# Moving the second edge sort to the start of a two-layer graph network, and all four layer-0 experts beside the edge gather

**Profile.** The page is one execution under the profiler, slowest core; times in us unless marked ns, Lnnn a source line. Parts: engine busy times, 40 slices in busy tenths (PEclk is TensorE's granted clock), DMA queues, the critical chain, the costliest instruction groups (busy, mean ns, idle before and its releaser), DMA issues. The chain is left out here.

```text
span 4398.2 us, 46918 instructions
## 1 busy us (share of the span) xinstructions
PE 2258.9 (51%) x13558; PEld 1598.9 (36%) x13558; DVE 2026.3 (46%) x4992; ACT 1375.7 (31%) x3007; POOL 1330.3 (30%) x1301
## 2 busy tenths in 40 slices
PE   3677455542000002665295856444444206899996
PEld 2532324532000001533153544222222104688874
DVE  6898355771000002893564444667777463111103
ACT  2479235640000000483142112544444101122221
POOL 0000040006777773003130004665654223200014
PEclk9999676765555555898598988677777557999998
DMA  1210112001100000201200012444444221445442
GB/s 62 93 37 0 47 40 71 0 1 25 8 8 7 7 7 17 95 2 32 83 5 22 0 37 67 149 158 152 157 155 137 68 62 55 148 176 196 180 140 76
DMA packets 163776, 305.87 MB, mean 70 GB/s; under 512 B 67906, under 2 KB 127588, under 8 KB 155972
## 3 DMA queue, kind: packets, MB, share of 16 engines
q0 software_dynamic: 66656, 153.23, 12.4%
q1 hardware_dynamic: 96996, 151.33, 10.2%
HBM read 209.42 MB, written 94.71 MB: 69 GB/s over the span
## 5 line engine op out<-in xcount | busy, mean ns | idle before, releaser
L1623 POOL DMA_INDIRECT ge_near<-gat_src,s_other x512 | 526.5, 1028 | 525.1 <-POOLq L73 360.3
L2578 POOL DMA_INDIRECT he_buf<-wh_dram,he_idx x400 | 393.2, 983 | 186.9 <-issue 186.3
L987 DVE TENSOR_TENSOR XN<-s_a,row 128x2048 bf16<-128x2048 f16 x57 | 69.7, 1224 | 691.3 <-remote 515.1
L2743 DVE SCALAR_TENSOR_TENSOR he_buf<-he_buf,he_dec 128x128 f32<-128x128 f32 x750 | 231.0, 349 | 92.0 <-issue 22.1
L1200 ACT ACTIVATE s_far<-row,s_ki 128x512 f16<-128x512 f16 (+1 forms) x456 | 262.7, 665 | 21.2 <-DVE s_nsr L1036 12.7
L1131 PE MATMUL bank<-s_ob,XN 128*128 128x32 bf16 x912 | 76.2, 189 | 371.5 <-issue 328.8
L2648 ACT ACTIVATE he_buf<-he_buf,he_e 128x128 f32<-128x128 f32 x800 | 240.8, 389 | 28.2 <-issue 26.1
L1188 ACT COPY arena<-bank 128x512 f32 (+1 forms) x25 | 14.6, 585 | 729.1 <-remote 541.4
L1132 PE MATMUL bank<-s_ob,XN 128*128 128x32 bf16 x912 | 75.1, 188 | 320.4 <-issue 315.2
L2213 ACT ACTIVATE x_hT<-bank,x_w 128x256 f32<-128x256 f32 x256 | 121.2, 473 | 371.5 <-PE bank L2190 371.5
L2199 PE MATMUL bank<-x_w,x_hT 128*128 128x256 f32 x1024 | 229.4, 382 | 6.8 <-ACT x_hT L2213 6.7
(11 more groups left out here) (617 smaller groups left out, 5907.7 us busy)
## 6 DMA issues: line engine op xcount, KB each, us to landing
he_result<-he_buf SPq DMA_DIRECT2D x25, 2080.0 KB
XN<-s_a_dram SPq DMA_DIRECT2D x57, 512.0 KB
x_x<-zero SPq DMA_DIRECT2D x1, 8192.0 KB, 27.0
ge_near<-gat_src,s_other POOLq DMA_INDIRECT x512
x_xs<-x_x SPq DMA_DIRECT2D x32, 256.0 KB
x_y<-x_ys SPq DMA_DIRECT2D x32, 256.0 KB
he_buf<-wh_dram,he_idx POOLq DMA_INDIRECT x400
ge_result<-arena SPq DMA_DIRECT2D x1, 6144.0 KB
```

Of the source, the lines that this page charges most:

```text
L1623: pool.indirect_dma_start(out=G[:, c, :], out_offset=None, in_=m.gat_src, in_offset=bass.IndirectOffsetOnAxis(ap=ed.other[:, c:c + 1], axis=0)
L2578: pool.indirect_dma_start(out=buf[j][:, c, 0:HF + H], out_offset=None, in_=m.wh_dram, in_offset=bass.IndirectOffsetOnAxis(ap=idx[j][:, c:c ...
L2743: dve.scalar_tensor_tensor(v[:, c, f], prev[:, f], dec[j][:, c, h:h + 1], v[:, c, f], ALU.mult, ALU.add)
```

**Timings so far.**

- time, median of 3 (lowest to highest): 4420.14 us (4419.34 to 4421.74)
- profiled execution: its time, its span: 4400.01 us, 4398.2 us
- TensorE matmul busy: 2258.9 us (51%)
- VectorE busy: 2026.3 us (46%)
- ScalarE busy: 1375.7 us (31%)
- GpSimd busy: 1330.3 us (30%)
- mean granted TensorE clock: 0.76 of full speed

**Reference program.**

```python
xn = _layernorm(x)
x = x + L0_gnn(xn, edge_index, ...) + L0_mix(xn, ...)
x = x + L0_ffn(_layernorm(x), ..., edges0)       # the change is here
xn = _layernorm(x)
x = x + L1_gnn(xn, edge_index, ...) + L1_mix(xn, ...)
x = x + L1_ffn(_layernorm(x), ...)

def L0_ffn(x, edges0, ...):                      # 4 experts, top 2
    h = (x @ W_gat).reshape(M, HEADS, NUM_EXPERTS)
    e = leaky_relu(a_src[src] + a_dst[dst], 0.2)
    alpha = segment_softmax(e, dst)
    agg = segment_sum(h[src] * alpha[:, :, None], dst) + b_gat
    scores = layernorm(agg).reshape(M, HEADS, NUM_EXPERTS).mean(1)
    topk_s, topk_i = top_k(scores, 2);  w = softmax(topk_s)
    for ei in range(4):
        g = where(topk_i == ei, w, 0.0).sum(-1)
        out = out + g[..., None] * (gelu(x @ W1[ei] + b1[ei]) @ W2[ei] + b2[ei])
```

**Patch.** The second sort moves to the start, right behind the first, with a table of its own. Behind layer 0's second layer norm one block now holds the spread of the logits, the gather (behind the spread's stores on GpSimd) and all four experts. VectorE instead of ScalarE takes an expert's result out of PSUM, adds its bias and writes it to one buffer; three of the four results are stored to DRAM chunk by chunk, and loaded back while the carry rows are made. The merge has no expert beside it, and behind the gates a new function adds the four results to x. All four experts' weights are loaded in that block, ahead of the spread's clearing store on the same queue.

```diff
+                sort_edges(m, ed1, io["key1"], io["other1"], io["line1"])   # behind the first sort
...
-        sort_edges(m, next_edges, *next_lists, beside, arena)
...
-        spread_logits(m, "gs", ed, spread, m.gat_dst, dst_logits, beside_spread)
+            with nc.Block() as block:
+                @block.sync
+                def _(sp):
+                    s.bounds(sp)
+                    ex.load(sp)
+                    s.sync(sp)
+                    ex.store(sp)
+                @block.gpsimd
+                def _(pool):
+                    pool.wait_ge(logits_ready, 1)
+                    s.gpsimd(pool)
+                    for t in range(nb):
+                        if t >= 2:
+                            pool.wait_ge(rows[t % 2], 16 * BC * (t // 2))
+                        for c in range(t * BC, (t + 1) * BC):
+                            pool.indirect_dma_start(out=G[:, c, :], out_offset=None, in_=m.gat_src,
+                                                    in_offset=bass.IndirectOffsetOnAxis(ap=ed.other[:, c:c + 1], axis=0)
+                                                    ).then_inc(rows[t % 2], 16)
...
+                @block.vector
+                def _(dve):
...
+                    s.positions(dve)
+                    ex.vector(dve, 0)
+                    s.spread(dve)
+                    for e in range(1, 4):
+                        ex.vector(dve, e)
+                @block.tensor
+                def _(pe):
+                    for e in range(4):
+                        ex.tensor(pe, e)
+                @block.scalar
+                def _(act):
+                    for e in range(4):
+                        ex.scalar(act, e)
...
-            load_early(sp, 2)
+            ex.reload(sp)
         carry_rows(m, "gc", ed, H, F, last, carry, reload)
-        merge_nodes(m, "gm", ed, spread, H, F, result, carry, m.agg0, den, own_e, m.hg, early, FIRST)
+        merge_nodes(m, "gm", ed, spread, H, F, result, carry, m.agg0, den, own_e, m.hg)
...
+class Experts0:
...
+    def store(self, sp):
+        for e in range(self.E - 1):
+            for c in range(NCH + 1):
+                lo, hi = c * 4 * D, min((c + 1) * 4, NT) * D
+                sp.wait_ge(self.kept, e * NT + min(4 * c + 4, NT) + 2)
+                sp.dma_start(self.y_dram[e][:, lo:hi], self.m.XN[:, lo:hi]).then_inc(self.stored, 16)
+                sp.wait_ge(self.stored, 16 * (e * (NCH + 1) + c + 1))
+                sp.sem_inc(self.freed, 1)
+    def reload(self, sp):
+        for e in range(self.E - 1):
+            sp.dma_start(self.place[e], self.y_dram[e]).then_inc(self.back, 16)
...
+    def vector(self, dve, e):
...
+            if e:
+                dve.wait_ge(self.freed, c + ((e - 1) * (NCH + 1) + 1))
             for j in range(nt):
+                dve.wait_ge(self.down, c * 4 + (e * NT + j + 1))
+                dve.tensor_tensor(m.XN[:, bass.ds(c * (4 * D) + j * D, D)], m.ps[4 + j % 2][:P, 0:D], w.b2[e][:, :],
+                                  ALU.add).then_inc(self.kept, 1)
...
+def combine0(m, ex):
...
+            for e in (3, 0, 1, 2):
+                for t in range(NT):
+                    x = m.X[:, t * D:(t + 1) * D]
+                    dve.scalar_tensor_tensor(x, ex.place[e][:, t * D:(t + 1) * D], m.gate0[:, t, e:e + 1], x,
+                                             ALU.mult, ALU.add)
+                dve.drain()
...
-                experts(m, "x0", w, gates[2:], 512, load0, first=2, after_tile=add_early)
+                combine0(m, ex)
```

More of the change, by code:

```diff
@@ L851, with __init__ @@
     SPLIT = 3221225472.0
-    def __init__(self, m, ed, key_in, other_in, line_in, arena=None):
+    def __init__(self, m, ed, key_in, other_in, line_in):
         self.m, self.ed, self.key_in, self.other_in, self.line_in = m, ed, key_in, other_in, line_in
@@ L860, in __init__ @@
         self.val2 = m.sb(tag + "_val2", [128, cols, 2], FP16)
-        self.H = arena.all if arena is not None else m.sb(tag + "_H", [128, (cols + 1) * KB])
+        self.H = m.sb(tag + "_H", [128, (cols + 1) * KB])
         self.H3 = self.H[:, 0:(cols + 1) * KB].rearrange("p (t b) -> p t b", b=KB)
@@ L1202, in scalar_move, with sort_edges @@
             last.then_inc(self.far4, 1)
-def sort_edges(m, ed, key_in, other_in, line_in, beside=lambda block: None, arena=None):
+def sort_edges(m, ed, key_in, other_in, line_in):
     with Stage(m):
-        s = Sort(m, ed, key_in, other_in, line_in, arena)
+        s = Sort(m, ed, key_in, other_in, line_in)
         with m.nc.Block() as block:
-            beside(block)
             @block.sync
@@ L1432, in _, with merge_nodes @@
                 sp.wait_ge(stored, 16)
-def merge_nodes(m, tag, ed, sp_, H, F, result, carry, agg, den, own_e=None, own_f=None, early=None, first=0):
+def merge_nodes(m, tag, ed, sp_, H, F, result, carry, agg, den, own_e=None, own_f=None):
     nc, cols = m.nc, ed.cols
@@ L1533, in _ @@
                     dve.drain().then_inc(free, 1)
[L1535 to L1539, removed]
             @block.scalar
             def _(act):
-                parts = [(0, first, first + 1), (0, first + 1, first + 2), (0, first + 2, NCH + 1), (1, 0, 1), (1, 1, 2)]
                 for g in range(NT // GT):
-                    if early is not None:
-                        early.scalar(act, *parts[g])
                     act.wait_ge(exps, g + 1)
@@ L1551, in _ @@
                     act.drain().then_inc(expd, 1)
-                if early is not None:
-                    early.scalar(act, 1, 2, NCH + 1)
 class GatNodes(NodeProduct):
@@ L1599, in rows, with gat_edges @@
         return self.hg[:, t, :]
-def gat_edges(m, ed, next_edges, next_lists, w, near, early, load_early, arena):
+def gat_edges(m, ed, ex, near, arena):
     nc, io = m.nc, m.io
@@ L1638, in gat_edges @@
         carry = m.dram("ge_carry", [128, W + 1])
[L1639 to L1646, removed]
-        r_stored = m.sem("ge_r_stored")
@@ L1648, in gat_edges @@
[L1648 to L1657, removed]
-        spread_logits(m, "gs", ed, spread, m.gat_dst, dst_logits, beside_spread)
+        r_stored = m.sem("ge_r_stored")
+        with Stage(m):
+            s = SpreadLogits(m, "gs", ed, spread, m.gat_dst, dst_logits)
+            rows = [m.sem(f"ge_rows{i}") for i in range(2)]
+            logits_ready = m.sem("ge_logits_ready")
+            with nc.Block() as block:
[16 more added lines that the diff above has]
+                                                    ).then_inc(rows[t % 2], 16)
+                    for j in range(2):
+                        pool.wait_ge(rows[j], 16 * BC * (nb // 2))
+                @block.vector
+                def _(dve):
+                    dve.tensor_copy(dst_logits[:, :, :], m.hg[:, :, 20:24])
+                    dve.tensor_tensor(own_e[:, :, :], m.hg[:, :, 16:20], m.hg[:, :, 20:24], ALU.add)
+                    dve.drain().then_inc(logits_ready, 1)
+                    dve.scalar_tensor_tensor(own_e[:, :, :], own_e[:, :, :], 0.2, own_e[:, :, :], ALU.mult, ALU.max)
+                    s.positions(dve)
[11 more added lines that the diff above has]
+                        ex.scalar(act, e)
@@ L1845, in load, with __init__, tensor @@
         sp.dma_start(self.b2[i][:, :], b2.partition_broadcast(P)).then_inc(self.arrived[i], 16)
[L1848 to L1864, removed]
+class Experts0:
+    E, FC = 4, 4
+    def __init__(self, m, near, arena):
+        self.m = m
+        self.w = ExpertWeights(m, "x0", 512, self.E, arena.take)
+        self.hT = arena.take("x0_hT", [128, self.FC, CH])
+        self.place = [near[:P, 0:NT * D], arena.all[:P, 0:NT * D], arena.all[:P, NT * D:2 * NT * D], m.XN]
+        self.y_dram = [m.dram(f"x0_y{e}", [P, NT * D]) for e in range(self.E - 1)]
+        self.up, self.acted, self.down, self.kept, self.stored, self.freed = (
+            m.sem("x0_" + x) for x in ("up", "acted", "down", "kept", "stored", "freed"))
+        self.back = m.sem("x0_back")
+    def load(self, sp):
+        io = self.m.io
+        for e in range(self.E):
+            self.w.load(sp, e, io["L0_ffn_W1"][e], io["L0_ffn_b1_cols"][e], io["L0_ffn_W2"][e], io["L0_ffn_b2"][e])
+    def store(self, sp):
[9 more added lines that the diff above has]
+            sp.dma_start(self.place[e], self.y_dram[e]).then_inc(self.back, 16)
+    def tensor(self, pe, e):
+        m, w, FC = self.m, self.w, self.FC
+        pe.wait_ge(w.arrived[e], w.landed[e])
         def body(c, nt):
@@ L1869, in body @@
                 for k in range(K2):
-                    last = pe.matmul(m.ps[f % 4][:, 0:nt * P], w.w1[i][:, k, f * 128:(f + 1) * 128],
+                    last = pe.matmul(m.ps[f % 4][:, 0:nt * P], w.w1[e][:, k, f * 128:(f + 1) * 128],
                                      m.XT[:, bass.ds(c * CH + k * N, nt * P)], start=k == 0, stop=k == K2 - 1)
@@ L1874, in body, with scalar @@
             for j in range(nt):
-                pe.wait_ge(self.moved, c * 4 + (e * NT + j + (2 if j == 0 else 1)))
```

(35 more changed lines are left out.)

**Forecast.** GpSimd's row gather (691 us) was taken as the bound, with sort and experts standing behind it. The new stretch summed to 1376 us against 1549, 173 less; with 10 added for stores, 4255 us, range 4190 to 4430.

**Effect.** Run time went up by 2.2%.

| | before | after |
|---|---|---|
| time, median of 10 runs | 4416.44 us (4399.40 to 4426.55) | 4513.42 us (4492.71 to 4535.80) |
| ratio after / before, 95% interval | | 1.0218 [1.0194, 1.0242] |
| profiled execution: its time, its span | 4400.01 us, 4398.2 us | 4499.13 us, 4497.4 us |
| TensorE matmul, VectorE busy | 2258.9, 2026.3 us | 2245.2, 2019.8 us |
| ScalarE, GpSimd busy | 1375.7, 1330.3 us | 1339.2, 1327.8 us |

A forecast was written before the change was run, and what follows sets the result against it.

The forecast's parts named there:

- that the gather would hide the four experts: Layer 0's row gather: its 691 us hide four experts of about 100 us each, leaving nothing of them behind it.
- The side it named as less likely: Beside the gather: experts crawl at 1.40 us an instruction, some 2.3 experts (235 us) follow, 4490 us; slower given 0.20.
- the second sort at the front: Right behind the first sort: 25 blocks against the first's 32, which take 410 us, so 320 us.
- The term for edge arithmetic and carry rows: Behind the gather: 108 us, from 93 before and three reloads ahead of the carry.
- gather: GpSimd's 512 indirect row loads: 526.5 us of work and 164.9 us of issue gaps, 691 us.
- weights and placements: At the front with the second sort: weights, clear and 25 placements take 80 us, some 50 before.
- merge: The merge behind the gather, without experts beside it: 95 us.
- gates and combining: Behind the merge: gates 30 us, and combining 100 tiles of 0.485 us, with gaps, 52 us.
- The stores of three experts beside the gather: Storing three experts' results during the gather: 10 us added on top of the summed terms.
- the forecast sum: Sort, weights and placements, gather, edge arithmetic and carry, merge, gates, combining: 1376 us against 1549, so 173 us less.

**Why the prediction was wrong.**

The prediction was 4255 us, faster; the kernel went from 4416.4 to 4513.4 us, ratio 1.0218 [1.0194, 1.0242].

**The main cause: beside the gather the experts hardly ran.** The gather issues 512 indirect loads of 128 rows, one every 1.25 us where nothing holds it up, 1.35 on average. While it does, TensorE's results reach the other engines at the pace of one instruction per 1.40 us: a chunk of an expert (500 nodes) takes 134 us in place of 14.7, and only 312 of the experts' 1,248 matmul records fell into the gather's 694 us. The other 776 ran behind it and held the end up by 258 us, where the prediction had 0. With loads of 125 rows, which start every 1.51 us, the gather took 86 us longer, but all four experts ended inside it at full pace and the kernel came to 0.9839 [0.9814, 0.9865] of the kernel before. With 128 rows and a spacer (3.3 us apart) they ended inside it too. With 128 rows and a wait for each block of 16 to land (1.355 us apart on average) they did not. With at most four loads in flight TensorE kept its pace for 45 us, while the loads came 1.65 us apart, and lost it within some 16 us once they came every 1.25 us. So how often these loads start decides it; their number, their 128 rows and how many are in flight do not by themselves.

**The step that failed: that the gather would hide the four experts.** The prediction put nothing behind the gather for them, because two experts had run at full pace beside the merge's 50 indirect loads and because their loops are short. The observation was right. But the two kinds of load differ, and the trace of the kernel before showed it: in the merge 1.21 us of work and 0.30 us of gap, in the gather 0.94 and 0.30. The first is slower than TensorE's step beside the gather, the second faster. The prediction quoted both the 1.25 and the 1.40 us and took the slowness for something of the sort's; that the sort crawled only while the gather ran and some 26 us behind it (2,535 of its matmuls passed in the 308 us behind the gather, 410 in the 691 us beside it) spoke for the gather. A second train of such loads stood in the same trace: in layer 1 loads of 128 rows come every 1.25 us in groups of 16, and there a third kind of work falls into steps of 0.70 and 1.40 us (records starting at 2859.15, 2860.56, 2861.96, 2862.67 and 2863.38 us) after 14.5 us at full pace, and leaves them in the pause behind the group. The side it named as less likely, that the experts crawl as the sort did and 235 us of them follow, at 4490 us, is what happened (258 us, 4513).

**Moving the sort was priced nearly right, and was worth nothing.** 320 us were forecast for the second sort at the front, 309 measured. Behind the gather it had cost 308 us. So the gain had to come whole from the experts in the gather, and there was none. Beside the gather only the victim was exchanged, four experts for a sort.

**The term for edge arithmetic and carry rows was mis-sized: 108 us forecast, 152 measured.** The prediction added 15 us for three reloads ahead of the carry rows' store. They are 9.6 MB in the same queue as 12.5 KB which the merge waits for: the small store landed 73.0 us after its issue, against 8.7 before, and that stretch took 93 us against 35. With the reload put behind the store the kernel took 4458.4 us, 55 us less than 4513.4.

**The other terms held**: gather 690 us (691 forecast), weights and placements 71 (80), merge 106 (95), gates and combining 65 (82). The stores of three experts beside the gather, for which 10 us were added, cost nothing that shows: the slow step is there in the first expert, before anything waits for a store. Two rows were read a little off, without weight for the outcome: 2.6 us is the idle time between the sort's matmuls, which start 2.80 us apart, and the last expert of the kernel before ended at about 2567 us, not 2560, so the stretch was 1556 us and the forecast sum would have saved 180 us, not 173.

**What was not settled** is what the two engines share. The steps of 1.40 us (and of 0.70 us, where TensorE picks up behind the last load of the kernel before) look like turns at something that both use, and the gather's own loads fall to 1.40 us in stretches. That the slow step outlasts the last transfer by 26 us, in the kernel before and after, looks like a backlog there. But no run here isolates it, and that TensorE has its full pace beside loads every 1.51 us is not explained by turns alone. Nor was an average interval between 1.36 and 1.51 us tried, or loads of 125 rows at 1.25 us. And the times of the changed kernels come with spans and clocks that a profiler recorded, so whether the recording has a part in the slow step is open too.

**What to carry to other kernels.**

Before work is put beside a train of indirect loads, find in the trace at what interval the loads start and what ran at full pace beside loads of that same interval; "it ran beside indirect loads elsewhere" is not enough if those were a fifth slower. When an engine crawls beside something, ask whether the crawl goes with the work or with its neighbour, and look at what follows when the neighbour stops (here full pace came back some 26 us behind its last transfer). And when a stage waits for a small store, keep bulk loads that nobody wants yet behind it in the queue.

**What was not expected of the hardware.**

- By the profile's record TensorE's instructions ended in bursts on time (8 matmuls in 3.78 us), but other engines learned of it late: VectorE read a tile 18.1 us after its last matmul had ended (1456.95 to 1475.09 us). The granted clock fell as well (0.58 in the gather, 0.94 behind it; 1.00 with loads of 125 rows). The two levels are a factor of two apart and the chunk was slower by a factor of nine, so the low clock does not explain it.
- A slower load made a faster kernel: 125 rows took 1.21 us each and 128 rows 0.94 us, and the kernel with the longer gather was 167 us faster than the changed kernel.
- A memset of 128 x 256 (0.33 us) and a drain between two loads on GpSimd raised the interval from 1.25 to 3.26 us on average.
- The reload of the tables of 125 partitions ran at about 134 GB/s, the store of the segment sums from 128 partitions just ahead of it at 374 and more, by the DMA view of the changed kernel from 2396 to 2480 us, in steps of 2.1 us (first the busy share of the 16 DMA engines in tenths):

```profile
DMA  8889988103333332333332333223332323322332
GB/s 374 378 374 663 421 374 374 47 12 98 134 134 134 138 146 122 134 134 134 146 122 122 134 146 146 122 122 146 146 134 122 134 110 158 146 122 122 146 158 122
```

9.6 MB at 134 GB/s are 72 us, the carry's 73.0 us. The Trainium skill, "DMA: Bandwidth & Descriptors", section "Why a DMA increments its semaphore by 16 and not by 1", says that such a transfer is split over the largest number of DMA engines, up to 16, that divides the slowest dimension of both its sides: 16 for 128 partitions. For 125 that makes 5, an estimate worked out from this rule. The trace agrees: 5 packets were under way at once for 70.6 us of the reload and 16 for 12.8 us of the store, by the transfer records, and the bandwidths fit about in size (134 / 374 = 0.36; 5 / 16 = 0.31). No run here changed the number of partitions of that reload alone.
